# Cross-attention and a routed expert layer on one core: the logits' place, two routing passes, and the bias products

## The chip, the cores and the metric

The kernel runs on one core of a Trainium2 chip. Its engines are TensorE (PE, whose weight loads the profile lists as PEld), VectorE (DVE), ScalarE (ACT), GpSimd (POOL) and SyncE (SP, which issues most transfers). The metric is the device time of one launch in microseconds (us). The kernel before took 1293.47 us, the median of three runs from 1292.24 to 1295.87.

## The reference, cut to what matters

```python
# x (16, 512, 256), ctx (16, 1601, 256), mask (16, 512, 1601); fp32
def attention(q, keys, values, mask):
    Q, K, V = q @ Wq + bq, keys @ Wk + bk, values @ Wv + bv
    scores = einsum('bik,bjk->bij', Q, K) / sqrt(256)
    probs = softmax(where(mask == 0, -inf, scores))
    return layernorm(einsum('bij,bjk->bik', probs, V)) * ln_gamma + ln_beta

def experts(x):                               # 8192 tokens, 8 experts, capacity 1024 each
    gates = softmax(x @ wg)
    e = argmax(gates)                         # one expert for each token
    pos = cumulative count of earlier tokens with the same e
    keep = pos < 1024
    slot = e * 1024 + clip(pos, 0, 1023)
    disp[slot] += x * keep                    # scatter into (8, 1024, 256)
    h = relu(disp @ w1[e] + b1[e])            # hidden size 1024
    eo = h @ w2[e] + b2[e]
    return eo[slot] * gate_of_the_chosen * keep

x = x + attention(layernorm(x), ctx, ctx, mask)
x = x + experts(layernorm(x))
```

The place of a token in its expert needs the count of all tokens before it, so the 16 batches are routed in order.

## The kernel before, in words

**Arithmetic.** A product in fp32 is made of three: each operand is split into a high and a low part, and PE forms high x high, low x high and high x low (lines 930 to 932 and 1348 to 1350). A high part is ScalarE's copy of a PSUM bank or a loaded tile; the low part is a subtraction by DVE (attention's own operands) or POOL (the context's rows and the experts' weights).

**Attention.** A batch has 4 tiles of 128 queries; a tile is a step t, and t % 4 is called its quarter r. The software pipeline runs t from FIRST_STEP = -4 to LAST_STEP = 68. In its first half a step makes four score chunks of 402 keys of tile t. Between them PE turns (transposes) attn of tile t - 2 and the four parts of probs of tile t - 1. The second half forms the value of tile t - 2 and probs x context of tile t - 1 (outp, j = 0 to 13). It also holds the next batch's own work: in quarter 1 the transposed normalised tokens (xn), in quarter 2 the query product (qk), in quarter 3 the product that counts places for the batch before (places). Last of all it turns the normalised row of tile t - 3 (xn2) and multiplies it with wg (the logits).

**The turn banks.** All transposes and small products go through three PSUM banks in rotation. The list TURNS, which turn_groups writes step by step, gives each group its number, and number modulo 3 is its bank. turn_bank lets PE write a bank only when its last group has been read: by ScalarE's copy (evac) and, for the kinds in READ_BY_DVE, by DVE's low part too. Where a group stands in the list so sets whose readers it waits for.

**DVE and POOL.** In a step DVE makes the low parts as the turns come, between them the residual row (x1) and its statistics, then the max over the scores (L780). Behind it stand the value's statistics and the row's normalisation (normalise, L713). In quarter 3 it also finds the best expert of the finished batch (router, five parts), the places, and the statistics of the tokens of a later batch (token_stats; its last part, shiftx, is L696). shiftx waits for POOL's rstdx (L443), behind which POOL splits a part of the context (low_part, L434).

**Start and hand-over.** At the start PE makes products of the weights and biases (L946 to L956), with wq_t and wk_t in the mask's buffer, before the first tokens are turned. At the end POOL scatters the rows of a batch into slots in DRAM by indirect transfers (L488), one each for a tile; the last batch's four go out together. Then it makes w1_lo and w2_lo of the first expert (L499, L501).

**Experts.** Each of 8 experts takes two groups of 512 slots. The rows are loaded (L1198), normalised by DVE (L1338), turned (L1380), split and multiplied with eight hidden blocks of w1 (hps) and then w2 (acc).

Nothing reorders instructions: each engine runs the code of its block in the order written, and semaphores hold it.

## Time and profile before

| | value |
|---|---|
| median of three runs | 1293.47 us |
| the profiled execution's own time | 1294.21 us |
| its span in the profile | 1292.4 us |
| PE busy | 1235.4 us, 96% |
| DVE, ScalarE, POOL busy | 978.5, 758.2 and 564.5 us |
| attention, then the hand-over, then the experts | up to about 889, to 908.5, to the end |

The span is the time from the first to the last record of one profiled execution. Busy time is a sum over instructions, an average over stages of unlike kinds, so the questions are asked of single steps: what PE waits for there and what stands behind the wait. In a timeline a row is an instruction or a run of equal ones, with its start, its length and, in brackets, the idle time before it and who ended it. Neighbouring products overlap, so what one adds to the time is the distance from its start to the next one's.

### The profile page before, as it was taken

What the parts mean: (1) busy time and instruction counts of PE and PEld (TensorE: products, weight loads), DVE (VectorE), ACT (ScalarE), POOL (GpSimd) and SP (SyncE); (2) the same over time, 40 slices, a digit from 0 to 9 for tenths busy, and PEclk for the clock granted to TensorE, in tenths of its full rate; (3) what the DMA queues carried; (4) which work ended last, traced back from release to release, by engine and by line L of the source; (5) the groups of instructions that cost most, each with busy time, mean ns of one, the idle gap of its engine ahead of it and who ended that gap; (6) DMA issues with size and microseconds to landing.
All of it is one profiled execution on the core that took longest, in us unless ns stands there. A gap on an engine that the chain in (4) does not pass through costs nothing.

```text
span 1292.4 us, 23725 instructions
## 1 busy us (share of the span) xinstructions
PE 1235.4 (96%) x8625; PEld 1166.0 (90%) x8625; DVE 978.5 (76%) x2376; ACT 758.2 (59%) x1431; POOL 564.5 (44%) x548
## 2 busy tenths in 40 slices
PE   6899999999999999999999999992999999999997
PEld 5899999999999999999999999992899999999996
DVE  4678887888878887888778887864687687777774
ACT  5677776777777676777777776660234334334331
POOL 3243445444544435444453445426064255345342
PEclk9899999999999999999999999995899999999999
DMA  6967635436345364462644525422231231231200
GB/s 200 297 206 233 222 109 196 174 130 215 129 168 198 102 232 144 142 219 78 225 151 156 200 98 184 139 88 93 70 114 51 93 115 65 83 127 66 74 30 13
DMA packets 96964, 181.93 MB, mean 141 GB/s; under 512 B 8880, under 2 KB 76822, under 8 KB 96720
## 3 DMA queue, kind: packets, MB, share of 16 engines
q1 hardware_dynamic: 90704, 166.31, 38.3%
q0 software_dynamic: 6144, 14.09, 2.9%
q8 instruction: 70, 1.15, 0.4%
q14 instruction: 46, 0.38, 0.1%
HBM read 149.38 MB, written 33.82 MB: 142 GB/s over the span
## 4 chain that ended last, share of the span: by engine, by line
PE 79%; ACT 10%; DVE 6%; issue 2%; DMA 1%; POOL 1%; SPq 0%; POOLq 0%; DVEq 0%; ACTq 0%
PE scores L930 7%; PE turn L984 7%; PE scores L932 6%; PE scores L931 6%; PE hps L1348 5%; PE acc L1348 5%; PE hps L1349 5%; PE hps L1350 5%; PE acc L1349 5%; PE acc L1350 5%; PE outp L932 4%; PE outp L930 4%; PE outp L931 4%; ACT probs L605 4%; PE turn L1097 2%
## 5 line engine op out<-in xcount | busy, mean ns | idle before, releaser
L930 PE MATMUL outp<-ctx_hi,probsT_hi 128*128 128x256 f32 (+1 forms) x832 | 240.4, 289 | 0.0
L932 PE MATMUL outp<-ctx_hi,probsT_lo 128*128 128x256 f32 (+1 forms) x832 | 233.2, 280 | 0.0
L931 PE MATMUL outp<-ctx_lo,probsT_hi 128*128 128x256 f32 (+1 forms) x832 | 232.7, 280 | 0.0
L1262 ACT ACTIVATE hid_hi<-hid 128x512 fp32r<-128x512 f32 x128 | 81.0, 633 | 237.2 <-DVE hid L1310 237.2
L930 PE MATMUL scores<-ctxT_hi,qkT_hi 128*128 128x402 f32 x512 | 199.1, 389 | 6.9 <-DVE rowmax L780 5.3
L655 DVE TENSOR_TENSOR probsT_lo<-turn,probsT_hi 128x512 fp32r<-128x512 f32 (+1 forms) x256 | 149.8, 585 | 45.9 <-ACT probsT_hi L511 43.3
L931 PE MATMUL scores<-ctxT_lo,qkT_hi 128*128 128x402 f32 x512 | 177.9, 347 | 0.0
L932 PE MATMUL scores<-ctxT_hi,qkT_lo 128*128 128x402 f32 x512 | 177.9, 347 | 0.0
L511 ACT ACTIVATE probsT_hi<-turn 128x512 fp32r<-128x512 f32 (+1 forms) x256 | 131.4, 514 | 70.3 <-PE turn L984 61.1
L1310 DVE TENSOR_SCALAR hid<-hps,room 128x512 f32<-128x512 f32 x128 | 95.7, 748 | 86.3 <-PE hps L1350 85.8
L930 PEld LDWEIGHTS outp<-ctx_hi,probsT_hi 128*128 128x128 f32 (+1 forms) x832 | 156.8, 188 | 0.7
L931 PEld LDWEIGHTS outp<-ctx_lo,probsT_hi 128*128 128x128 f32 (+1 forms) x832 | 156.7, 188 | 0.7
L932 PEld LDWEIGHTS outp<-ctx_hi,probsT_lo 128*128 128x128 f32 (+1 forms) x832 | 156.1, 188 | 0.0
L450 POOL TENSOR_TENSOR row<-ve,halves 128x1 f32<-128x1 f32 x64 | 35.9, 561 | 263.0 <-DVE ve L766 262.9
L1348 PE MATMUL acc<-ctx_hi,hid_hi 128*128 128x256 f32 x512 | 146.8, 287 | 1.0 <-DVE hid_lo L1315 0.9
L1349 PE MATMUL acc<-ctx_lo,hid_hi 128*128 128x256 f32 x512 | 144.1, 281 | 0.0
L1350 PE MATMUL acc<-ctx_hi,hid_lo 128*128 128x256 f32 x512 | 143.5, 280 | 0.0
L605 ACT ACTIVATE probs<-probs,negmax 128x1608 f32<-128x1608 f32 x64 | 104.9, 1639 | 48.2 <-DVE negmax L790 48.2
L984 PE MATMUL turn<-ident,probs 128*128 128x128 f32 (+1 forms) x832 | 132.8, 273 | 0.3 <-DVE probsT_lo L655 0.3
L465 POOL TENSOR_TENSOR rstd<-ve,halves 128x1 f32<-128x1 f32 x64 | 46.2, 722 | 177.4 <-DVE ve L810 177.4
L543 ACT ACTIVATE mask_neg<-mask_in,masked 128x804 bf16<-128x804 uint32 (+1 forms) x128 | 122.3, 956 | 0.0
L434 POOL TENSOR_TENSOR ctx_lo<-ctx_lo_raw,ctx_hi 128x768 fp32r<-128x768 f32 (+2 forms) x48 | 114.9, 2395 | 3.9 <-ACT ctx_hi L526 3.4
(160 smaller groups left out, 3322.3 us busy)
## 6 DMA issues: line engine op xcount, KB each, us to landing
mask_in<-in_mask_BxSxS_ik SPq DMA_DIRECT2D x64, 800.5 KB, 4.4
ctxT_lo_raw<-in_ctx_1024T SPq DMA_DIRECT2D x32, 804.0 KB, 7.1
room<-in_L_ffn_w SPq DMA_DIRECT2D x16, 1024.0 KB, 5.6
ctx_lo_raw<-in_ctx SPq DMA_DIRECT2D x16, 640.0 KB, 7.4
slots<-blank SPq DMA_DIRECT2D x8, 1040.0 KB, 9.7
rows<-slots SPq DMA_DIRECT2D x16, 520.0 KB, 3.4
room<-in_x SPq DMA_DIRECT2D x16, 512.0 KB, 9.5
ctx_lo_raw<-in_ctx SPq DMA_DIRECT2D x16, 512.0 KB
```

The source lines that it names most:

```text
L434: last = g.tensor_tensor(out=ctx_lo[par][:, j0:full, :], in0=ctx_raw[par][:, j0:full, :], in1=ctx_hi[par][:, j0:full, :].bitcast(F32), op= ...
L511: a.activation(out, in_, kw.pop("func", ACT.Copy), **kw).then_inc(S["turn_evac"], 1)
L543: made = a.activation(mask_neg[:, k0:k1], mask_in[:, k0:k1].bitcast(U32), ACT.Relu, bias=masked[:], scale=-MASKED)
L605: a.activation(probs[:], probs[:], ACT.Exp, bias=negmax[:, t % 2:t % 2 + 1], accum_out=rowsum[:, t % 2:t % 2 + 1]).then_inc(S["exp_done"], 1)
L655: ins = TT(out=out, in0=psum, in1=hi.bitcast(F32), op=ALU.subtract)
L930: mm(out, w_hi, m_hi, start=first, stop=False)
L931: mm(out, w_hi, m_lo, start=False, stop=False)
L932: return mm(out, w_lo, m_hi, start=False, stop=last)
L984: last = nc.tensor.transpose(bank[0:n, o:o + P], probs[:, j * P:j * P + n], ident[:])
L1348: mm(out, w_hi, m_hi, start=first, stop=False)
L1349: mm(out, w_hi, m_lo, start=False, stop=False)
L1350: return mm(out, w_lo, m_hi, start=False, stop=last)
```

## The change

The row of a tile is now normalised at the end of its step on DVE, and turned in the next step's first half, right behind attn's turn (row_turn, tile t - 4). The logits' product follows after the second chunk (logits_product). ScalarE's copies move with them. This holds for the first 61 tiles; the last three keep the old place. The last batch is routed in two passes: an early one, at step EARLY_STEP = 66, counts and scatters its first three tiles, and a second one, at step 67, the last tile. Batch 14's four scatters now go out together in step 64.

Of the bias products, those with bq that make qbias go behind the first xn turn, the others behind the first query product; wq_t and wk_t move from the mask's buffer to the rows' and SP's wait before an early mask load goes. ScalarE and DVE keep the order that these need: the first batch's key bias comes behind its first max, and the sums for it and the second batch's token statistics and normalisation move into step 0. The statistics of the tokens are spread over quarters 2 and 3. DVE makes w1_lo and w2_lo in place of POOL, and in the experts' first block PE waits for the low parts of the rows one at a time.

From the second piece on, the diff has eight spaces of indentation taken off.

```diff
...
+EARLY_STEP = NT + 2
+def routed_late(n):
+    return 0 <= n < NT - 3
+def routed_last(n):
+    return NT - 3 <= n < NT
+def router_pass(t):
+    if t == EARLY_STEP:
+        return NB
+    if t % QT == 3 and batch_ok(t // QT - 1):
+        return t // QT + (t > EARLY_STEP)
+    return 0
 def turn_groups(t):
     out = []
     b, r = t // QT + 1, t % QT
     if tile_ok(t - 2):
         out.append(("attn", t - 2, 0))
-    if tile_ok(t - 1):
-        out += [("probs", t - 1, c) for c in range(NC)]
+    if routed_late(t - 4):
+        out.append(("xn2", t - 4, 0))
+    for c in range(NC):
+        if c == 1 and routed_late(t - 4):
+            out.append(("logits", t - 4, 0))
+        if tile_ok(t - 1):
+            out.append(("probs", t - 1, c))
     if tile_ok(t - 2):
         out.append(("value", t - 2, 0))
     if batch_ok(b):
         if r == 1:
             out += [("xn", b, 0), ("xn", b, 1)]
+        if t == FIRST_STEP + 1:
+            out.append(("qbias", 0, 0))
         if r == 2:
             out += [("qk", b, 0), ("qk", b, 1)]
-    if batch_ok(b - 2) and r == 3:
-        out.append(("places", b - 2, 0))
-    if tile_ok(t - 3):
-        out += [("xn2", t - 3, 0), ("logits", t - 3, 0)]
+        if t == FIRST_STEP + 2:
+            out.append(("biases", 0, 0))
+    if router_pass(t) and t != EARLY_STEP:
+        out.append(("places", b - 2, 1 if b - 2 == NB - 1 else 0))
+    if routed_last(t - 3):
+        out.append(("xn2", t - 3, 0))
+    if t == EARLY_STEP:
+        out.append(("places", NB - 1, 0))
+    if routed_last(t - 3):
+        out.append(("logits", t - 3, 0))
     return out
 BANKS = 3
-SETUP_TURNS = [("setup", 0, 0), ("setup", 0, 1), ("product", 0, 0), ("biases", 0, 0)]
-READ_BY_DVE = ("product", "biases", "probs", "attn", "xn", "qk", "value", "places")
-NOT_BY_ACT = ("biases", "value", "places")
+SETUP_TURNS = [("setup", 0, 0), ("setup", 0, 1), ("product", 0, 0)]
+READ_BY_DVE = ("product", "qbias", "biases", "probs", "attn", "xn", "qk", "value", "places")
+NOT_BY_ACT = ("qbias", "biases", "value", "places")
...
-wq_t, wk_t = (mask_in[:, n * KT * D:(n + 1) * KT * D].bitcast(F32).rearrange("p (k n) -> p k n", k=KT)
-              for n in range(2))
...
+wq_t, wk_t = (row[n][:].rearrange("p i w -> p (i w)")[:, 0:KT * D].rearrange("p (k n) -> p k n", k=KT)
+              for n in range(2))
...
-            if t == -1:
-                sp.wait_ge(S["turn_full"], TURN_NO[("biases", 0, 0)] + 1)
...
-        if t == FIRST_STEP:
+        if t in (FIRST_STEP, 0):
             token_rstd(at, 1)
-        if t == FIRST_STEP:
+        if t == FIRST_STEP + 1:
...
-            if r == 0:
+            if r == 0 and b - 2 < NB - 1:
...
-            for i in range(QT) if b - 2 == NB - 1 else SCATTERED[r]:
...
+            if b == NB:
+                scatter(k, range(QT) if r == 0 else ())
+            elif b < NB:
+                scatter(k, SCATTERED[r])
+        if t in (EARLY_STEP, LAST_STEP):
+            early = t == EARLY_STEP
+            pool.wait_ge(S["token_set"], NB)
+            pool.wait_ge(S["slot_ready"], NB if early else NB + 1)
+            pool.wait_ge(S["gate_done"], NB if early else NB + 1)
+            scatter((NB - 1) % 2, range(QT - 1) if early else (QT - 1,))
...
+    def scatter(k, tiles):
+        for i in tiles:
+            g.indirect_dma_start(
...
-    pool.wait_ge(W["w1_hi_set"], HB)
-    g.tensor_tensor(out=w1_lo, in0=w1_in, in1=w1_hi.bitcast(F32), op=ALU.subtract).then_inc(W["w1_lo_set"], HB)
-    pool.wait_ge(W["w2_hi_set"], HB)
-    g.tensor_tensor(out=w2_lo, in0=w2_in, in1=w2_hi.bitcast(F32), op=ALU.subtract).then_inc(W["w2_lo_set"], HB)
...
+    def logits_copy(at, n):
+        g = ("logits", n, 0)
+        if n % QT == 0 and n > 0:
+            act.wait_ge(S["below_set"], n // QT)
+        if at.t == EARLY_STEP:
+            act.wait_ge(S["below_set"], NB)
+        evac(at, g, at.t, 1, logits[:, n % QT, :], turn[TURN_NO[g] % BANKS][:, 0:EXPERTS])
...
+        if routed_late(t - 4):
+            row_turned(at, t - 4)
         for c in range(NC):
+            if c == 1 and routed_late(t - 4):
+                logits_copy(at, t - 4)
...
+            if b >= 0:
+                kb_sums(b + 1, 0, 2)
+        if t == 0:
+            kb_sums(0, 0, QT)
...
-        if batch_ok(b + 1) and r == 0 and t > FIRST_STEP:
+        if batch_ok(b + 1) and r == 0 and t > 0:
             tokens_norm(at)
...
+        if t == FIRST_STEP + 2:
+            act.wait_ge(S["turn_low"], SPLITS[("qbias", 0, 0)] + 1)
...
-        if tile_ok(t - 3):
...
+        if t == FIRST_STEP + 2:
+            act.wait_ge(S["weights_in"], 32)
+            a.activation(wv_hi[:], wv[:], ACT.Copy).then_inc(S["wv_hi_set"], 1)
+        if routed_last(t - 3):
+            row_turned(at, t - 3)
+        if t == 0:
+            tokens_norm(at)
         if batch_ok(b + 1) and r == 1:
             ctxT_high(at, (b + 1) % 2, 0)
...
+            ctxT_high(at, (b + 1) % 2, 1)
...
-        if tile_ok(t - 3):
...
-        if batch_ok(b + 1) and r == 1:
-            ctxT_high(at, (b + 1) % 2, 1)
+        if routed_last(t - 3):
+            logits_copy(at, t - 3)
...
-        stats = batch_ok(b + 2) and r == 3
+        stats = batch_ok(b + 2) and r == 3 and b >= 0
+        first_stats = batch_ok(b + 2) and r == 2 and b >= 0
...
-        router(at, 0)
...
-        router(at, 1)
-        if stats:
-            token_stats(at, 0, 2)
+        if t != EARLY_STEP:
+            router(at, 0)
...
-        router(at, 2)
-        if stats:
-            token_stats(at, 1, 2)
+        if t != EARLY_STEP:
+            router(at, 1)
+        if first_stats or stats:
+            token_stats(at, 0 if first_stats else 2, 2)
...
-        router(at, 3)
-        if stats:
-            token_stats(at, 2, 2)
+        if first_stats or stats:
+            token_stats(at, 1 if first_stats else 3, 2)
+        if t != EARLY_STEP:
+            router(at, 2)
...
-        router(at, 4)
-        if stats:
-            token_stats(at, 3, 2)
-        if tile_ok(t) and r == 0:
-            dve.wait_ge(S["kb_sum_set"], at.count(lambda t: QT * (t // QT + 1)))
-            TS(kb16[b % 2][:], kb_sum[:], bqk[:], SCALE, ALU.add, ALU.mult).then_inc(S["kb_set"], 1)
+        if t != EARLY_STEP:
+            router(at, 3)
+            router(at, 4)
+        else:
+            for part in range(3):
+                router(at, part)
+        if tile_ok(t) and r == 0 and t > 0:
+            key_bias(at)
+        if t == 0:
+            dve.wait_ge(S["wv_lo_set"], 1)
...
+            if t == 0:
+                key_bias(at)
...
+        if t == 0:
+            for i in range(QT):
+                token_stats(at, i, 1)
+            token_moments(at, 1)
+            token_shift(at, 1)
+        if routed_last(t - 3):
             normalise(at)
+        if t == EARLY_STEP:
+            for part in (3, 4):
+                router(at, part)
...
+        if routed_late(t - 3):
+            normalise(at)
...
+        if router_pass(t):
             places(at)
+        if t == NT:
+            dve.wait_ge(W["w1_hi_set"], HB)
+            TT(out=w1_lo, in0=w1_in, in1=w1_hi.bitcast(F32), op=ALU.subtract).then_inc(W["w1_lo_set"], HB)
...
     def places(at):
+        n, k, last = router_pass(at.t), (at.batch - 1) % 2, at.batch - 1 == NB - 1
+        g = ("places", at.batch - 1, 1 if n > NB else 0)
+        i0, i1 = (0, QT) if not last else (QT - 1, QT) if n > NB else (0, QT - 1)
...
-    dve.wait_ge(S["turn_full"], TURN_NO[("biases", 0, 0)] + 1)
-    v.tensor_copy(qbias[:], turn[0][:, 0:KT])
...
+    dve.wait_ge(W["w2_hi_set"], HB)
+    dve.wait_ge(scatter_done[(NB - 1) % 2], 16 * NT // 2)
+    TT(out=w2_lo, in0=w2_in, in1=w2_hi.bitcast(F32), op=ALU.subtract).then_inc(W["w2_lo_set"], HB)
...
+    def qbias_product(at):
+        bank = turn_bank(at, ("qbias", 0, 0), at.t, QT)
...
+    def kbias_product(at):
+        pe.wait_ge(S["setup_done"], 1)
+        bank = turn_bank(at, ("biases", 0, 0), at.t, QT)
...
+    def row_turn(at, n):
+        pe.wait_ge(S["xn2_done"], n + 1)
+        bank = turn_bank(at, ("xn2", n, 0), at.t, 1)
+        for k in range(KT):
+            last = nc.tensor.transpose(bank[:, k * P:k * P + P], xn2[:, k * P:k * P + P], ident[:])
+        last.then_inc(S["turn_full"], 1)
+    def logits_product(at, n):
+        pe.wait_ge(S["turn_evac"], at.count(nth(EVACS, ("xn2", n, 0), at.t)))
+        bank = turn_bank(at, ("logits", n, 0), at.t, 1)
+        for k in range(KT):
+            last = mm(bank[:, 0:EXPERTS], xn2T[:, k, :], wg[:, k, :], start=(k == 0), stop=(k == KT - 1))
+        last.then_inc(S["turn_full"], 1)
...
+            if c == 0 and routed_late(t - 4):
+                row_turn(at, t - 4)
+            if c == 1 and routed_late(t - 4):
+                logits_product(at, t - 4)
...
+        if t == FIRST_STEP + 1:
+            qbias_product(at)
...
+        if t == FIRST_STEP + 2:
+            kbias_product(at)
+        if router_pass(t) and t != EARLY_STEP:
+            places_product(at)
+        if routed_last(t - 3):
+            row_turn(at, t - 3)
+        if t == EARLY_STEP:
+            places_product(at)
...
+        if routed_last(t - 3):
+            logits_product(at, t - 3)
...
-            if hb == 0:
-                pe.wait_ge(S["x_lo"], at.count(lambda n: KT * (n // HB + 1)))
...
+                if hb == 0:
+                    pe.wait_ge(S["x_lo"], at.count(lambda n: KT * (n // HB) + k + 1))
...
```

**PE, quarter 0.** The first half of a quarter 0 step, before. turn0 to turn2 are the three banks; attn, probs and xn2 are transposed (xn2 is the row, xn2T its transpose). The pair of logits' products has just gone, ahead of the step.

```order
L1043 MATMUL turn1<-ident,attn 128x128 [waits turn_low,attn_ready]
L1043 MATMUL turn1<-ident,attn 128x128
L984 MATMUL turn2<-ident,probs 128x128 [waits turn_evac,exp_done]
L984 MATMUL turn2<-ident,probs 128x128 x3
L930 MATMUL scores<-ctxT_hi0,qkT_hi0 128x402
L931 MATMUL scores<-ctxT_lo0,qkT_hi0 128x402
L932 MATMUL scores<-ctxT_hi0,qkT_lo0 128x402
L930 MATMUL scores<-ctxT_hi0,qkT_hi0 128x402
L931 MATMUL scores<-ctxT_lo0,qkT_hi0 128x402
L932 MATMUL scores<-ctxT_hi0,qkT_lo0 128x402
L984 MATMUL turn0<-ident,probs 128x128 [waits turn_evac]
L984 MATMUL turn0<-ident,probs 128x128 x3
```

In the changed kernel, the same place in the batch whose attn goes to turn1, as above; the two rows of that turn stand just ahead of these.

```order
L1179 MATMUL turn2<-ident,xn2 128x128 [waits turn_low,xn2_done]
L1179 MATMUL turn2<-ident,xn2 128x128
L1104 MATMUL turn0<-ident,probs 128x128 [waits turn_low,exp_done]
L1104 MATMUL turn0<-ident,probs 128x128 x3
L1041 MATMUL scores<-ctxT_hi1,qkT_hi1 128x402
L1042 MATMUL scores<-ctxT_lo1,qkT_hi1 128x402
L1043 MATMUL scores<-ctxT_hi1,qkT_lo1 128x402
L1041 MATMUL scores<-ctxT_hi1,qkT_hi1 128x402
L1042 MATMUL scores<-ctxT_lo1,qkT_hi1 128x402
L1043 MATMUL scores<-ctxT_hi1,qkT_lo1 128x402
L1187 MATMUL turn1<-wg,xn2T 128x8 [waits turn_low,turn_evac]
L1187 MATMUL turn1<-wg,xn2T 128x8
```

The row's turn and the logits have come into the first half. Before, turn1 is written next by the third probs turn; now by the logits, one score chunk (six products) after the first probs turn, with a wait for turn_low, the low part of attn.

**DVE, the end of quarter 3 and the start of quarter 0.** Before; slotf and slot0 are the places, gsum the gates' sum, shiftx the tokens' shift, rsum the softmax's 1 / sum.

```order
L875 TENSOR_TENSOR slotf<-base,place 128x4 [waits base_set]
L878 TENSOR_TENSOR slot0<-slotf,over 128x4 [waits part_set,over_set]
L880 TENSOR_REDUCE gsum<-gates 128x4 [waits gates_done]
L882 RECIPROCAL row0<-gsum 128x4 [waits gsum_set]
L696 SCALAR_TENSOR_TENSOR shiftx<-mvx,rstdx 128x4 [waits rstdx]
L721 RECIPROCAL rsum<-rowsum 128x1 [waits exp_done]
L655 TENSOR_TENSOR attnT_lo<-turn1,attnT_hi 128x256 [waits turn_evac]
L655 TENSOR_TENSOR probsT_lo<-turn2,probsT_hi 128x512 [waits turn_evac]
```

After:

```order
L990 TENSOR_TENSOR slotf<-base,place 128x4 [waits base_set]
L993 TENSOR_TENSOR slot1<-slotf,over 128x4 [waits part_set,over_set]
L951 TENSOR_REDUCE gsum<-gates 128x4 [waits gates_done]
L953 RECIPROCAL row1<-gsum 128x4 [waits gsum_set]
L757 SCALAR_TENSOR_TENSOR shiftx<-mvx,rstdx 128x4 [waits rstdx]
L788 RECIPROCAL rsum<-rowsum 128x1 [waits exp_done]
L716 TENSOR_TENSOR attnT_lo<-turn1,attnT_hi 128x256 [waits turn_evac]
L716 TENSOR_TENSOR probsT_lo<-turn0,probsT_hi 128x512 [waits turn_evac]
```

The order is the same: shiftx, with its wait for POOL's rstdx, stands ahead of attn's low part in both. Only the banks have new numbers.

**POOL, the end of attention.** Before, from the third scatter of batch 14 on; row and slot with the number 1 are the last batch's.

```order
L488 DMA slots<-row0,slot0 8192x260
L450 TENSOR_TENSOR row1<-ve2,halves 128x1 [waits var2]
L488 DMA slots<-row0,slot0 8192x260
L488 DMA slots<-row1,slot1 8192x260 [waits gate_done,token_set,slot_ready,consts]
L488 DMA slots<-row1,slot1 8192x260 x3
L499 TENSOR_TENSOR ctxT_lo0<-room,ctxT_hi0 128x2x1024 [waits w1_hi_set]
L501 TENSOR_TENSOR ctx_lo0<-room,ctx_hi0 128x2048 [waits w2_hi_set]
```

After:

```order
L479 DMA slots<-row0,slot0 8192x260 [waits gate_done,token_set,slot_ready,consts]
L479 DMA slots<-row0,slot0 8192x260 x3
L489 TENSOR_TENSOR row1<-ve2,halves 128x1 [waits var2]
L504 TENSOR_TENSOR rstd1<-ve1,halves 128x1 [waits var1]
L489 TENSOR_TENSOR row1<-ve2,halves 128x1 [waits var2]
L479 DMA slots<-row1,slot1 8192x260 [waits gate_done,slot_ready,token_set]
L479 DMA slots<-row1,slot1 8192x260 x2
L479 DMA slots<-row1,slot1 8192x260 [waits gate_done,slot_ready,token_set]
```

Batch 14's four scatters stand together ahead of the last two steps' small operations, three of the last batch's go out in a first set and one alone in a second, and the two subtractions are gone from POOL.

## Rows read from the trace of the kernel before

**Rows 1.** Busy us, share of the span and instructions of each engine.

```profile
PE 1235.4 (96%) x8625; PEld 1166.0 (90%) x8625; DVE 978.5 (76%) x2376; ACT 758.2 (59%) x1431; POOL 564.5 (44%) x548
```

**Rows 2.** PE's waits: line, releaser, us in total, times, longest us.

```profile
PE turn L1097 <- ACT xn2T L511: 6.0, 21, 0.5
...
PE scores L930 <- DVE qkT_lo L657: 1.6, 1, 1.6
```

**Rows 3.** Stretch, us; busy PE, PEld, DVE, ACT, POOL; PE clock, DMA share, GB/s.

```profile
487.62:500.42 12.80, 12.51 (x97) 12.08 (x97) 9.96 (x38) 9.04 (x21) 5.32 (x7) 1.00 0.28 95
500.42:512.78 12.36, 12.29 (x92) 11.90 (x92) 11.10 (x34) 10.30 (x21) 6.18 (x6) 1.00 0.42 150
```

**Rows 4.** PE in a quiet quarter: start, us, instruction, [idle before <-releaser].

```profile
472.39 0.51 PE L1097 MATMUL turn<-wg,xn2T 128*128 128x8 f32 x4
472.76 0.43 PE L930 MATMUL scores<-ctxT_hi,qkT_hi 128*128 128x402 f32 x1
473.03 0.35 PE L931 MATMUL scores<-ctxT_lo,qkT_hi 128*128 128x402 f32 x1
473.21 0.35 PE L932 MATMUL scores<-ctxT_hi,qkT_lo 128*128 128x402 f32 x1
...
473.95 0.38 PE L1043 MATMUL turn<-ident,attn 128*128 128x128 f32 x2
474.17 0.38 PE L984 MATMUL turn<-ident,probs 128*128 128x128 f32 x2
```

**Rows 5.** PE across a step boundary that waits.

```profile
499.38 0.28 PE L932 MATMUL outp<-ctx_hi,probsT_lo 65*128 65x256 f32 x1
499.95 0.61 PE L1097 MATMUL turn<-wg,xn2T 128*128 128x8 f32 x4 [0.29 <-ACT xn2T L511]
...
503.37 0.60 PE L984 MATMUL turn<-ident,probs 128*128 128x128 f32 x4
```

**Rows 6.** DVE, in three stretches of the same two batches.

```profile
483.76 1.83 DVE L703 TENSOR_TENSOR ctxT_lo<-ctxT_lo_raw,ctxT_hi 128x1608 fp32r<-128x1608 f32 x1
...
495.68 1.81 DVE L780 CUSTOM_DVE_ANT_0 probs<-scores,mask_neg 128x1608 f32<-128x1608 f32 x1
...
501.47 2.70 DVE L696 SCALAR_TENSOR_TENSOR shiftx<-mvx,rstdx 128x4 f32<-128x4 f32 x1
...
504.17 0.40 DVE L655 TENSOR_TENSOR attnT_lo<-turn,attnT_hi 128x256 fp32r<-128x256 f32 x1
```

**Rows 7.** POOL there; and line 696: min/median/max ns, from first to last us.

```profile
501.23 2.93 POOL L434 TENSOR_TENSOR ctx_lo<-ctx_lo_raw,ctx_hi 128x1280 fp32r<-128x1280 f32 x1
...
L696 DVE SCALAR_TENSOR_TENSOR shiftx<-mvx,rstdx x16: 165/2704/2871, 10.2 to 766.1; 128x4 f32<-128x4 f32 x16
```

**Rows 8.** Two us at the end of attention, columns as in rows 3.

```profile
876.00:877.00 1.00, 0.44 (x2) 0.20 (x2) 0.09 (x1) 0.41 (x2) 0.69 (x1) 1.00 0.10 31
877.00:878.00 1.00, 0.61 (x4) 0.62 (x5) 0.96 (x3) 0.00 (x0) 0.00 (x0) 0.91 0.13 41
```

**Rows 9.** PE at the start.

```profile
13.10 1.71 PE L952 MATMUL turn<-bq,mask_in 128*128 128x1 f32 x8
...
17.36 1.91 PE L1011 MATMUL turn<-ident,room 128*128 128x128 f32 x8
...
37.01 0.70 PE L930 MATMUL scores<-ctxT_hi,qkT_hi 128*128 128x402 f32 x1 [5.30 <-DVE rowmax L780]
37.51 0.54 PE L931 MATMUL scores<-ctxT_lo,qkT_hi 128*128 128x402 f32 x1
```

**Rows 10.** POOL, DVE and PE at the hand-over to the experts.

```profile
894.67 0.97 POOL L488 DMA_INDIRECT slots<-row,slot  x1 [0.30 <-issue]
...
900.11 4.50 POOL L501 TENSOR_TENSOR ctx_lo<-room,ctx_hi 128x2048 fp32r<-128x2048 f32 x1
...
900.47 4.30 DVE L1338 TENSOR_SCALAR xn<-rows 128x256 f32<-128x256 f32 x1 [10.43 <-DMA rows<-slots]
...
908.54 0.79 PE L1348 MATMUL hps<-xT_hi,ctxT_hi 128*128 128x512 f32 x1 [1.41 <-DVE xT_lo L1303]
```

More of the change, by code:

```diff
@@ L877, in places @@
-                dve.wait_ge(S["part_set"], at.count(nbatch))
-                TT(out=slot[k][:], in0=slotf[:], in1=over[:], op=ALU.add).then_inc(S["slot_ready"], 1)
-                dve.wait_ge(S["gates_done"], at.count(nbatch))
-                v.tensor_reduce(gsum[:], gates[:], AX.X, ALU.add).then_inc(S["gsum_set"], 1)
-                dve.wait_ge(S["gsum_set"], at.count(nbatch))
-                v.reciprocal(row[k][:, :, D + 2], gsum[:]).then_inc(S["gate_done"], 1)
+                if not last:
+                    if at.batch - 1 > 0:
+                        dve.wait_ge(S["token_next"], n - 1)
+                    v.tensor_copy(row[k][:, :, D + 3], token[:]).then_inc(S["token_set"], 1)
+                    dve.wait_ge(S["added_set"], n)
+                    TT(out=count[:], in0=count[:], in1=added[:], op=ALU.add).then_inc(S["count_set"], 1)
@@ L884, in _ @@
+                dve.wait_ge(S["base_set"], n)
+                TT(out=slotf[:], in0=base[:], in1=place[:], op=ALU.add).then_inc(S["part_set"], 1)
+                dve.wait_ge(S["over_set"], n)
+                dve.wait_ge(S["part_set"], n)
+                TT(out=slot[k][:, i0:i1], in0=slotf[:, i0:i1], in1=over[:, i0:i1], op=ALU.add).then_inc(S["slot_ready"], 1)
+                if not last:
+                    gate(at, i0, i1)
             dve.wait_ge(S["consts"], 10)
```

163 lines of the change are left out of this document (81 added, 82 removed).

## The prediction, made before the changed kernel was run

> **What bounds the kernel now.** I read the page first: TensorE (PE) is busy for 1235.4 of 1292.4 us [rows 1], so only what leaves PE idle, or adds to PE, moves the end. Next the list of PE's waits: 21 short ones before the logits' products, 6.0 us in all and each for ScalarE's copy of the turned row, and single ones of up to 1.6 us that left the clock whole [rows 2]. Then the stretches of a batch's last step (quarter 3) and the next batch's first (quarter 0): 12.80 and 12.36 us, PE busy for 12.51 and 12.29 of them, at full clock [rows 3]. Every batch repeats them. I time this pair from the start S of its quarter 3 step (487.62).
>
> **Taking the logits out of the second half.** In a quiet step the four products with wg take 0.37 us (472.39 to 472.76). The first scores product behind them is followed after 0.27 us, the next one after 0.18: 0.09 us is the price of changing over. Two transposes of attn take 0.22 us (473.95 to 474.17) [rows 4]. In a step that waits, the stretch from the last product with the context (499.38) to the next scores product (500.42) is 1.04 us; such products are 0.12 us apart, so 0.92 us leaves that end [rows 5]. In the new order the two transposes and four products stand between the first score chunks, beside other transposes, for 0.22 + 0.37 us. A quarter 3 step shrinks from 12.80 to 12.80 - 0.92 - 0.22 + 0.59 - 0.09 = 12.16 us; a step that did not wait gains only the 0.09.
>
> **The wait that takes its place.** The turns share three banks. In the new order the logits take the bank of attn's turn, so PE needs VectorE's (DVE) low part of attn for them; in the old order that bank went to the third probs turn, more than a chunk later. In quarter 0 this low part is late: it ends at 504.57, because the four-column shiftx before it takes 2.70 us [rows 6]. It is held while GpSimd (POOL) splits part of the context, from 501.23 to 504.16; of 16 shiftx the least takes 165 ns, the median 2704 [rows 7]. Both still wait for the same rstdx, and POOL still goes straight on with its split, so the hold stays in all 14 batches that have it.
>
> When does it end in the new order? DVE's chain from the max reduction (495.68) to the end of attn's low part (504.57) keeps its instructions and its 8.89 us. Its start hangs on the fourth probs part, which PE's longer first half delays by 0.22 + 0.37 - 0.09 = 0.50 us; two statistics moved to quarter 2 give back about 0.1. So S + 8.06 becomes S + 8.46, and the low part is ready at S + 17.35. PE reaches its logits after the 12.16 us step, the 2.95 us that now lie between the step's start and the second probs turn (503.37) less 0.09, and 0.22 for the row: S + 15.24. That is a wait of 2.1 us and a semaphore's delay. Queued behind it on PE are the logits, three probs turns and two score chunks; ScalarE waits for the logits with the second probs copy behind, and DVE for that copy.
>
> The second probs turn started at S + 15.75; now at 17.41 + 0.37 = 17.78. What follows in quarter 0 was 12.36 - 2.95 = 9.41 us and loses the row's 0.22 and some 0.70 at its end: 8.49. The pair goes from 25.16 to 26.27: **+1.11 us, times 14 is +15.5**. The other 34 steps give 0.09 each: **-3**. Bounds of the wait: zero if shiftx got in before POOL (then the pair gains 1.06 us), and about 3 us if DVE's max comes a further us late.
>
> **What the clock makes of it.** ScalarE's copy of attn comes late there too (two sums stand before it), so PE will idle a little before attn's turn and for 2 us soon after, with mostly transposes between. The granted clock fell in the us from 877, when PE had been busy for 0.44 and 0.61 of two us [rows 8], and inside the wait of 5.30 us at the start, behind which a scores product took 0.54 us in place of 0.35 [rows 9]. The wait of 1.6 us [rows 2] left it. Mine lies between, nearer the first in kind. I take it to fall in 12 of the 14 batches, and each fall to cost 1.8 us: half speed over about 4 us (an estimate), in which products take some 1.6 to 2 times as long, part of it hidden in the wait. **+21.6**. Bounds 0 and 14 x 2.5 = 35. The Trainium skill (TensorE: Matmul & The Clock Gate, section "Why this matters for your kernels") warns of idle gaps longer than this one; by it the clock holds, this term is nothing and the sum 1298. The us from 877 speaks against it.
>
> **Start.** The bias products, 13.10 to 17.36, leave the way of the first transposes, so the first queries and scores come up to 4 us earlier; the products go into times in which PE now idles around the queries. The first max no longer stands behind the key bias, so the wait of 5.30 us before the second step's scores shrinks [rows 9]. But ScalarE now has the next batch's normalisation ahead of its first probs copies, and that waits for a shiftx behind the same kind of hold; PE's fourth turn waits in its place. I keep **-1.5** of it, near the end where one wait replaces another; bounds -5 and +2. The Trainium skill (SBUF, section "Who interferes with whom") says that an instruction of DVE with at most one SBUF input is not held by POOL; the first max is one, and by that this term would lie near -5 and the sum at 1316. No row here shows it.
>
> **Hand-over to the experts.** Before, the last of four scatters (0.97 us, and 0.30 between two) goes out at 894.67 after the last routing pass; POOL then splits w1 and w2, 4.50 us each, and DVE's first normalisation of the rows takes 4.30 us, held by the second [rows 10]. Now three scatters leave after an early pass, and only one follows the last: 3 x 1.27 = 3.8 us, of which queueing behind the early three and the four of batch 14, now issued together, take one back: -2.8. Both splits become DVE's, w1's in an idle stretch, w2's while the rows load: DVE split 1608 columns in 1.83 us [rows 6], so 2048 take some 2.3 (estimate), hidden; were they as slow as POOL's, 1 us would show. The hold goes: -3.9. The products may start with the first half of the turned rows, where PE waited 1.41 us [rows 10]: -0.8. Sum **-7.5**, bounds -9 and -4.
>
> **Sum.** The profiled execution took 1294.21 us, 1.8 over its span and 0.7 over the median of 1293.47. 1294.2 + 15.5 - 3 + 21.6 - 1.5 - 7.5 = 1319.3, say 1319 us: slower.
>
> **Rivals.**
> 1. *The wait comes, the clock holds*: 1319.3 - 21.6 = 1298 us. For it: rows 3 show full clock through small waits. Against: the us from 877.
> 2. *The wait doesn't come or is half as long*, the case on the other side. For it: all rests on 2 us in DVE's order, where a small shift counts 14 times. Against: the hold was the same in every batch. Without the wait: 1294.2 - 15 - 3 - 1.5 - 7.5 = 1267; with half of it and a steady clock 1282. It decides where the wait is under about 1.6 us.
> 3. *POOL gets ahead in quarter 2 too.* There DVE's split of 1608 columns (483.76) starts shortly before POOL's product with kbias could; the moved row normalisation takes 0.3 us of that lead. If POOL wins, the split comes late by such a hold, 2.7 us, and after 1.3 us of slack the next step's first probs turn waits 1.4: 14 x 1.4 = 20 more, 1339 us. Against: as I count it DVE keeps a lead of 0.15 us.
> 4. *The change doing less than it says*: were the logits still to wait for ScalarE, the 6 us would stay. Their copy is a chunk ahead; I give it no chance of its own.
>
> **Chances.** Forecast (1308 to 1329) 0.60; rival 1 (1294 to 1301) 0.14; rival 2 (1265 to 1290) 0.16; rival 3 (over 1329) 0.10. The range from 1284 to 1329 leaves out rival 3 and half of rival 2; the likeliest case's own range is 1308 to 1329. What a measurement can tell from no change is 0.3%, or 3.9 us: under 1289.6 is faster, over 1297.4 slower. Rival 1 falls on both sides of the latter: faster 0.17, same 0.08, slower 0.75.
>
> **What would show it.** Right: in PE's waits 14 of about 2 us before the logits' first product, all in quarter 0 and released by DVE's low part of attn; none for ScalarE's copy of the row; shiftx still at 2.7 us; a granted clock below full once in most batches; quiet steps 0.09 us shorter; the first expert products 7 to 8 us sooner, counted from the end of attention. Wrong: a quarter 0 step without a wait, a whole clock throughout, or waits at the queries' banks. More than I count at the start or the hand-over would lower the time by as much and not turn it.

## The result

The changed kernel took 1308.9 us, the median of four runs (1308.14 to 1310.08), beside 1294.67 us for the kernel before (four runs, 1292.24 to 1298.45). The ratio is 1.0106, with a 95% interval from 1.0082 to 1.0130: slower by 1.1%. The prediction said 1319 us, in a range from 1284 to 1329. The direction and the mechanism held; the size was 10 us too large.

The page of the changed kernel, its first part, answers to [rows 1]: PE is busy for as long as before, in a span that is 13.9 us longer (1306.3 against 1292.4). By this sum the time went into idle stretches of PE. The sum hides that the falls of the granted clock, seen below, add busy time too.

```profile
PE 1234.5 (94%) x8630; PEld 1164.4 (89%) x8630; DVE 989.9 (76%) x2387; ACT 761.9 (58%) x1432; POOL 579.0 (44%) x546
```

The list of PE's waits (line, releaser, us in total, times, longest us) names them. The 21 waits for the copy of the turned row [rows 2] are down to two, and a wait for DVE's low part of attn stands in their place, at the first product of the logits. Of its 16 cases 14 lie in quarter 0, 1.65 to 1.73 us each:

```profile
PE turn L1187 <- DVE attnT_lo L716: 24.8, 16, 1.7
PE xps L1522 <- DVE xn L1480: 8.8, 1, 8.8
...
PE turn L1179 <- DVE xn L779: 6.0, 2, 3.6
PE turn L1195 <- ACT attn L693: 4.1, 16, 0.6
PE scores L1041 <- DVE rowmax L851: 2.2, 1, 2.2
...
PE turn L1187 <- ACT xn2T L551: 0.8, 2, 0.5
```

Two pairs of quarter 3 and quarter 0, with the columns of [rows 3], the first with a whole clock and the second with a fall (the granted clock is 0.89 of full speed over the step):

```profile
549.60:561.79 12.19, 12.19 (x97) 12.01 (x96) 9.17 (x28) 8.50 (x17) 5.71 (x6) 1.00 0.30 101
561.79:575.94 14.15, 12.29 (x92) 11.55 (x91) 11.98 (x41) 10.48 (x24) 5.94 (x6) 1.00 0.28 94
493.92:506.13 12.21, 12.21 (x97) 12.03 (x96) 9.16 (x28) 8.52 (x17) 5.73 (x6) 1.00 0.30 100
506.13:522.00 15.87, 14.02 (x92) 13.22 (x91) 12.12 (x41) 10.61 (x25) 6.24 (x6) 0.89 0.27 92
```

Quarter 3 has lost its idle time and 0.6 us; quarter 0 is 1.8 us longer and has 1.86 us without work on PE. In the second pair the same work keeps PE busy for 14.02 us in place of 12.29. The wait itself, in PE's timeline and DVE's and POOL's of that step (start, us, instruction, idle before it and its releaser):

```profile
509.45 0.34 PE L1043 MATMUL scores<-ctxT_hi,qkT_lo 128*128 128x402 f32 x1
511.45 0.58 PE L1187 MATMUL turn<-wg,xn2T 128*128 128x8 f32 x4 [1.66 <-DVE attnT_lo L716]
511.88 0.99 PE L1104 MATMUL turn<-ident,probs 128*128 128x128 f32 x4
512.52 0.68 PE L1041 MATMUL scores<-ctxT_hi,qkT_hi 128*128 128x402 f32 x1
...
508.22 2.68 DVE L757 SCALAR_TENSOR_TENSOR shiftx<-mvx,rstdx 128x4 f32<-128x4 f32 x1
510.83 0.15 DVE L788 RECIPROCAL rsum<-rowsum 128x1 f32<-128x1 f32 x1
510.90 0.40 DVE L716 TENSOR_TENSOR attnT_lo<-turn,attnT_hi 128x256 fp32r<-128x256 f32 x1
...
507.98 2.91 POOL L466 TENSOR_TENSOR ctx_lo<-ctx_lo_raw,ctx_hi 128x1280 fp32r<-128x1280 f32 x1
```

PE is done with its second chunk at 509.8 and gets the bank when attn's low part ends at 511.3. That part stood behind the four-column shiftx, which ended with POOL's split, as before [rows 6, 7]. This is a batch with a fall: the scores product behind the wait takes 0.68 us, where it takes 0.43 in the quarter 0 whose clock stays whole (at 567.96).

Where the 13.9 us between the two profiled executions lie, by the starts of the same instructions in both (the lengths of steps are from one step's first scores product to the next one's; attention ends with the first turn of the experts' rows, xps, and the experts with their last scatter):

| Stretch | before | changed | difference |
|---|---|---|---|
| to the start of step 4 | 77.0 | 70.6 | -6.4 |
| 14 quarters 0, without the clock | 12.36 each | 13.97 to 14.31 | +26.2 |
| quarters 3 | 12.80 | 12.20 | -7.6 |
| quarters 1 and 2 | 12.9; 14.9 | 12.85; 14.8 | -2.3 |
| step 60 (quarter 0 of the last batch) | 12.02 | 13.37 | +1.35 |
| four falls of the clock, 1.6 us each | | | +6.4 |
| step 62 to the end of attention | 46.8 | 49.8 | +2.9 |
| from there to the experts' first product | 20.2 | 12.0 | -8.2 |
| the experts | 378.0 | 379.6 | +1.6 |

The last row can't be told from the spread between executions: it is 378.0 and 382.7 us in the two traces with the old code behind that point, and 379.1 to 383.1 in those with the new. The first row is in part of that kind too. In the profiled execution before, PE's first products with the tokens took 0.63 us each, and 0.40 in the trace of the kernel before with shiftx moved (below), whose code is the same up to there. Step 4 began at 73.6 us in that one. Of the 6.4 us some 3.3 may thus lie in the execution and not in the change.

### The profile page after: what moved, and what is told of

It reads as the page before. It is cut to its first block, busy times and chain, and to the rows that moved or that the text cites. A ratio compares the mean times of both kernels' runs of the same rounds, so it can differ in the third digit from the quotient of the medians.

```text
span 1306.3 us, 23752 instructions
## 1 busy us (share of the span) xinstructions
PE 1234.5 (94%) x8630; PEld 1164.4 (89%) x8630; DVE 989.9 (76%) x2387; ACT 761.9 (58%) x1432; POOL 579.0 (44%) x546
## 4 chain that ended last, share of the span: by engine, by line
PE 79%; DVE 13%; issue 4%; ACT 2%; POOL 1%; DMA 1%; SPq 0%; POOLq 0%; DVEq 0%; ACTq 0%
PE turn L1104 7%; PE scores L1041 6%; PE scores L1043 6%; PE scores L1042 6%; PE outp L1043 6%; PE outp L1041 6%; PE outp L1042 6%; PE acc L1490 4%; PE hps L1490 4%; PE hps L1491 4%; PE hps L1492 4%; PE acc L1491 4%; PE acc L1492 4%; DVE probs L851 2%; PE turn L1187 2%
## 5 line engine op out<-in xcount | busy, mean ns | idle before, releaser
L1041 PE MATMUL outp<-ctx_hi,probsT_hi 128*128 128x256 f32 (+1 forms) x832 | 236.6, 284 | 0.0
L1041 PE MATMUL scores<-ctxT_hi,qkT_hi 128*128 128x402 f32 x512 | 195.7, 382 | 3.1 <-DVE rowmax L851 2.2
L489 POOL TENSOR_TENSOR row<-ve,halves 128x1 f32<-128x1 f32 x64 | 36.0, 562 | 278.5 <-DVE ve L833 278.5
L1104 PE MATMUL turn<-ident,probs 128*128 128x128 f32 (+1 forms) x832 | 137.9, 280 | 2.2 <-ACT probs L666 1.5
L851 DVE CUSTOM_DVE_ANT_0 probs<-scores,mask_neg 128x1608 f32<-128x1608 f32 x64 | 116.7, 1823 | 4.7 <-PE scores L1043 4.6
L1371 POOL TENSOR_TENSOR ctxT_lo<-room,ctxT_hi 128x256 fp32r<-128x256 f32 x56 | 44.1, 787 | 162.3 <-ACT ctxT_hi L1410 162.1
```

Source lines behind the costliest of these rows:

```text
L851: v.tensor_tensor_reduce(out=probs[:].rearrange("p (c w) -> p c w", c=NC), in0=scores[:, :, 0:CW], in1=mask_neg[:].rearrange("p (c w) -> p ...
L1041: mm(out, w_hi, m_hi, start=first, stop=False)
L1104: last = nc.tensor.transpose(bank[0:n, o:o + P], probs[:, j * P:j * P + n], ident[:])
```

## The experiments

**The wait's root.** In the changed kernel shiftx alone is moved, behind the residual row in quarter 0:

```diff
                         op0=ALU.mult, op1=ALU.add).then_inc(S["x1_done"], 1)
+                if batch_ok(b + 1) and r == 0 and t > 0:
+                    token_shift(at, 1)
...
-                if stats:
-                    token_shift(at, 2)
```

> The changed kernel with one move: shiftx of the next batches goes from the end of quarter 3 to quarter 0, behind the residual row and ahead of the second low part of probs. Theory: the 14 waits of 1.86 us before the logits' first product come from shiftx, held for 2.68 us by POOL's split; without it attn's low part is done at 2.8 us of the step, before PE asks for it at 3.1, so the waits go, quarter 0 shrinks from 14.15-14.31 to about 12.4 us, the clock stays whole, and the time is 1308.9 - 14 x 1.86 - 4 x 1.6 = 1276 us. Rival: POOL's split holds whatever DVE instruction stands there, so the hold passes on to attn's low part, the waits stay and the time is 1309 us.

Measured: 1275.68 us (ratio to the kernel before 0.9845, 0.9818 to 0.9873), 33 us less than the changed kernel. DVE and POOL in a quarter 0:

```profile
489.40 0.42 DVE L716 TENSOR_TENSOR attnT_lo<-turn,attnT_hi 128x256 fp32r<-128x256 f32 x1
490.27 0.69 DVE L716 TENSOR_TENSOR probsT_lo<-turn,probsT_hi 128x512 fp32r<-128x512 f32 x1 [0.45 <-ACT probsT_hi L551]
490.88 1.21 DVE L805 SCALAR_TENSOR_TENSOR row<-scaled,rstd,xres 128x256 f32<-128x256 f32 x1
492.02 0.15 DVE L757 SCALAR_TENSOR_TENSOR shiftx<-mvx,rstdx 128x4 f32<-128x4 f32 x1
...
488.89 2.92 POOL L466 TENSOR_TENSOR ctx_lo<-ctx_lo_raw,ctx_hi 128x1280 fp32r<-128x1280 f32 x1
```

shiftx takes 0.15 us. attn's low part runs unheld in the middle of the split (489.40 to 489.82); it reads one operand from PSUM and one from SBUF. The residual row reads more than one from SBUF and is held instead, to 492.1, where PE doesn't need it. By the Trainium skill (SBUF — State Buffer, section "Who interferes with whom") an instruction of DVE with at most one SBUF input, outside its two-port modes, does not contend with GpSimd; that is what separated the theory from the rival here, and the trace agrees. All 14 quarters 0 are 11.96 to 12.38 us, and the clock does not fall in one. Together with the next two runs this shows the root.

**The same move in the kernel before.**

> The kernel before with shiftx moved in the same way, nothing else. Theory: in the old order nothing on PE's way hangs on attn's low part so early, so the time stays at 1294 us within 2 us, and quarter 0 at 12.36. Rival: the hold costs the kernel before too, through the second probs turn or the row's chain behind it, and up to 0.3 us a batch come back: 1290 us.

Measured: 1296.75 us beside 1296.56 (ratio 1.0005, 0.9987 to 1.0024), quarter 0 at 12.35 to 12.37. The hold was there before and cost nothing. Only the order in which the banks are handed on made it count.

**The other parts without the new place.** The row's turn and the logits of all tiles go back:

```diff
 def routed_late(n):
-    return 0 <= n < NT - 3
+    return False
 def routed_last(n):
-    return NT - 3 <= n < NT
+    return 0 <= n < NT
```

> The changed kernel with the row's turn and the logits of all tiles in their old place in the second half; the start, the two passes and the hand-over stay as changed. Theory: only the new place costs, and the other parts bring what the two traces differ by at the start (-6.4 us) and from the end of attention (-5): quarter 0 at 12.36 us again, 1294 - 11.4 = 1283 us. Rival: the start's lead was only slack that the steps behind it take back, so no more than the hand-over remains: 1289 us.

Measured: 1286.21 us (0.9924, 0.9899 to 0.9950). Quarter 0 is 12.35 to 12.38 us again, the 21 short waits are back (5.4 us). The start and the hand-over are worth about 10 us by themselves, and the new place of the logits costs 22.7 us net. The theory holds, 3 us short: in its trace step 4 began at 71.6 us, a microsecond behind the changed kernel's, and the experts took 3.2 us more than in the trace of the kernel before, from which the 1294 and the 6.4 had been taken.

**How the clock's falls depend on the wait.** Dummy statistics of DVE go ahead of attn's low part in each quarter 0, three, then one, then two:

```diff
+                if batch_ok(b + 1) and r == 0 and t > 0:
+                    for i in range(3):
+                        v.bn_stats(pad[:, i, :], value[:])
                 if tile_ok(t - 2):
                     g = ("attn", t - 2, 0)
```

> The changed kernel with three dummy statistics of DVE, 1.0 us together, ahead of attn's low part in each quarter 0. Theory: PE's wait there is DVE's lateness one for one, so it grows from 1.86 to 2.86 us: +14 us. For the clock two theories: if a longer idle stretch makes the fall likelier, it falls in 8 to 14 of the batches in place of 4, +6 to +16 us more, 1329 to 1339 us; if the fall hangs only on where the wait lies and not on its length, it falls in 4 or 5 again and the time is 1323 us.

> The changed kernel with one dummy statistic (0.34 us) ahead of attn's low part in each quarter 0, a third of the earlier pad. The wait goes from 1.85 to about 2.2 us, the size that the prediction had. Theory: between 4 falls of the clock in 14 batches at 1.85 us and 14 at 2.8 us the count rises with the length of the wait: 8 to 14 falls, 14 x 0.34 = 4.8 us of wait and 4 to 10 falls more at 1.6 us each: 1320 to 1330 us. Rival: up to some length only where the wait lies decides, the falls stay at about one batch in three: 1314 us.

> The changed kernel with two dummy statistics (0.66 us together) ahead of attn's low part in each quarter 0. The profile's wait before the logits is 1.65 us without a pad (4 falls of the clock in 14 batches), about 2.0 with one (3 falls) and 2.6 with three (14 falls); with two it is 2.3. Theory: below a length of idle the falls depend on where the wait lies, above it each wait brings one, and 2.3 is below it: 2 to 6 falls, about 1309 + 9 + 0 = 1318 us. Rival: the count rises steadily with the length, half of the batches or more fall: 7 to 12 falls at 1.6 to 3 us, 1326 to 1345 us.

| Dummies | wait before the logits, us | falls in 14, profiled execution | quarter 0 whole; fallen, us | time, us |
|---|---|---|---|---|
| 0 | 1.65 | 4 | 14.2; 15.9 | 1308.9 |
| 1 | 2.0 | 3 | 14.6; 15.9 to 17.8 | 1313.38 |
| 2 | 2.3 | 14 | none; 16.2 to 18.2 | 1343.66 |
| 3 | 2.6 | 14 | none; 17.8 to 18.3 | 1356.8 |

The stretches of a quarter 0 with one dummy and with two (columns as above, each from its own kernel):

```profile
509.39:524.00 14.61, 12.44 (x92) 11.71 (x91) 12.43 (x42) 10.61 (x25) 6.23 (x6) 1.00 0.29 99
```

```profile
525.59:543.68 18.09, 15.59 (x92) 14.70 (x91) 12.77 (x43) 10.86 (x25) 6.25 (x7) 0.81 0.29 104
```

PE's busy time for the same 92 instructions goes from 12.44 to 15.59 us. So the count of falls does not rise steadily. From 1.65 to 2.0 us it stays at 3 or 4 (the rival of the second text), and at 2.3 us it is 14. There the theory of the third text fell, which expected 2 to 6, and its rival's count of 7 to 12 was passed too, though its time (1326 to 1345) was met. Besides, a fall costs more behind the longer waits: 1.6 us at 1.65; with two dummies 1.7 us in eight quarters and 3.3 in six (16.5 and 18.1, against 14.2 + 0.6 without a fall); with three about 2.9 in each. That is why three dummies took 1356.8 us, where the first text had the count (8 to 14) but 1329 to 1339 us.

These counts are each of one execution. Of the four with two dummies three took 1343 to 1346 us at a mean granted clock of 0.96, and one 1329.39 at 0.971: its falls were probably fewer or shorter, which no trace shows. So 14 of 14 is what the profiled execution showed and not a rule. What decides which batches fall at the shorter waits is open, and so is the part of the small idle time ahead of attn's turn and of the transposes between the two. In the changed kernel they lay three batches apart, in steps 12, 24, 36 and 48, and the waits there were no longer than the others.

**The start.** The first key bias goes ahead of the first max again:

```diff
-                if tile_ok(t) and r == 0 and t > 0:
+                if tile_ok(t) and r == 0:
                     key_bias(at)
...
-                    if t == 0:
-                        key_bias(at)
```

> The changed kernel with the first batch's key bias ahead of its first max again, on DVE; the bias products keep their new place. Theory: the step 0 max then waits for ScalarE's sums, and PE's wait before the second step's scores grows from 2.2 us towards the 5.3 of the kernel before: +2 to +3 us, 1311.5 us; from the first turn of tokens to the first quarter 0 of the next batch 57.6 us becomes 60. Rival: the lead comes from the bias products' new place alone, and this order costs under 0.5 us: 1309 us.

Measured: 1311.77 us, 2.9 more than the changed kernel. Its row in PE's waits:

```profile
PE scores L1038 <- DVE rowmax L851: 4.7, 1, 4.7
```

It was 2.2 us in the changed kernel and 5.3 before [rows 9]. From the first scores product to step 4 the trace has 51.0 us in place of 49.2. This order brings some 2 to 3 us of the start's lead. The rest fits the bias products' place: the first turn of tokens began at 12.9 to 13.4 us in every trace with the new place, at 15.7 and 17.4 in the two with the old one. Products put back by themselves were not tried.

**The hand-over.** POOL makes w1_lo and w2_lo again:

```diff
             ATTENTION.run(pool, step)
+            pool.wait_ge(W["w1_hi_set"], HB)
+            g.tensor_tensor(out=w1_lo, in0=w1_in, in1=w1_hi.bitcast(F32), op=ALU.subtract).then_inc(W["w1_lo_set"], HB)
...
```

> The changed kernel with the first expert's w1_lo and w2_lo made by POOL again, behind its last scatter. Theory: DVE's first normalisation of the rows is held by the second split (4.30 us before, 0.4 unheld), and what lies between the end of attention and the first product of the experts grows from 12.0 to 16 us or more: 1313 us. Rival: the scatter's arrival alone sets that stretch, as the last scatter leaves later than the splits take: within 0.5 us of 1309.

Measured: 1313.72 us. From the end of attention to the first product of the experts it is 15.8 us in place of 12.0: the hold costs 3.8, as the prediction had it (3.9). But the last steps are shorter, 48.3 us in place of 49.8: DVE's w1_lo had not been hidden. The net of the two is 2.3 us; the trace also has a fifth fall of the clock (1.6) and longer experts (1.6), so that the time of 1313 was met with their help.

**One routing pass.** EARLY_STEP is out of reach, one set of four scatters leaves after step 67:

```diff
-EARLY_STEP = NT + 2
+EARLY_STEP = -100
...
-                    scatter((NB - 1) % 2, range(QT - 1) if early else (QT - 1,))
+                    scatter((NB - 1) % 2, range(QT))
```

> The changed kernel with a single routing pass for the last batch and its four scatters together at the end. Theory: the early pass costs the last steps what it saves behind them: the stretch from step 62's scores to the end of attention goes from 49.8 back to 46.8 us (PE's wait for the row's normalisation from 3.6 to 1.2), the stretch behind it grows by the three scatters, 3 x 1.27 = 3.8 us, less what their landing hides: 1309 to 1310 us. Rival: the early pass is not the cause of the longer last steps: they stay at 49.8 and the time is 1312 us.

Measured: 1312.11 us, so the rival: the last steps stay at 49.7 us and the hand-over takes 15.0 in place of 12.0. The early pass brings 3 us and costs nothing. What lengthens the last steps stands in POOL's, DVE's and PE's timelines of the changed kernel:

```profile
892.81 2.53 POOL L479 DMA_INDIRECT slots<-row,slot  x1 [0.18 <-issue]
...
898.20 0.97 POOL L479 DMA_INDIRECT slots<-row,slot  x1 [0.30 <-issue]
899.19 0.58 POOL L489 TENSOR_TENSOR row<-ve,halves 128x1 f32<-128x1 f32 x1
...
892.14 2.28 DVE L920 TENSOR_TENSOR ctxT_lo<-room,ctxT_hi 128x2048 fp32r<-128x2048 f32 x1
...
899.88 0.41 DVE L779 TENSOR_SCALAR xn<-row,mv 128x256 f32<-128x256 f32 x1 [2.73 <-POOL row L489]
...
900.35 0.69 PE L1179 MATMUL turn<-ident,xn 128*128 128x128 f32 x2 [3.56 <-DVE xn L779]
```

The four scatters of batch 14 stand together ahead of the power (L489) that the row's normalisation needs, and the first of them takes 2.53 us in place of 1.04, because w1_lo on DVE runs beside it. With w1_lo back on POOL, in the run of the section on the hand-over, the same scatter took 1.04.

**Putting it together.** With shiftx behind the residual row come three smaller moves: attn's copy on ScalarE ahead of the last two sums, the copy of the token numbers ahead of the places' product, and w1_lo behind the attention on DVE.

```diff
-                if batch_ok(b + 1) and r == 3 and b >= 0:
-                    kb_sums(b + 1, 2, QT)
                 if tile_ok(t - 1):
...
                         .then_inc(S["attn_ready"], 1)
+                if batch_ok(b + 1) and r == 3 and b >= 0:
+                    kb_sums(b + 1, 2, QT)
...
+                if not last:
+                    if at.batch - 1 > 0:
+                        dve.wait_ge(S["token_next"], n - 1)
+                    v.tensor_copy(row[k][:, :, D + 3], token[:]).then_inc(S["token_set"], 1)
                 dve.wait_ge(S["turn_full"], at.count(nth(TURN_NO, g, at.t, QT)))
...
             ATTENTION.run(dve, step)
+            dve.wait_ge(W["w1_hi_set"], HB)
+            TT(out=w1_lo, in0=w1_in, in1=w1_hi.bitcast(F32), op=ALU.subtract).then_inc(W["w1_lo_set"], HB)
```

> The changed kernel with shiftx behind the residual row, and three smaller moves: ScalarE's copy of attn ahead of the last two sums of quarter 3 (PE's wait of 0.19 us before attn's turn goes: 14 x 0.2 = 2.8 us), the copy of the token numbers ahead of the places' product (in step 60 it is held for 2.79 us by POOL's split: 1.1 us), and w1_lo on DVE behind the attention in place of step 64 (1.5 us of the last steps). Theory: from 1275.7 us to 1270 us. Rival: PE's waits that go are replaced by those behind them (the probs turns wait for the same engines), and only the last steps' 1.5 us remain: 1274 us.

Measured: 1271.67 us (0.9817, 0.9795 to 0.9839), between the theory's 1270 and the rival's 1274. The first move works better than counted: quarter 0 is 11.96 to 11.99 us, 0.3 to 0.4 less. The other two give their gain back to a new hold, one on DVE and one on POOL:

```profile
796.25 2.70 DVE L977 TENSOR_TENSOR count<-count,added 128x8 f32<-128x8 f32 x1
...
870.63 2.29 DVE L1014 TENSOR_TENSOR ctxT_lo<-room,ctxT_hi 128x2048 fp32r<-128x2048 f32 x1
...
871.02 2.74 POOL L479 DMA_INDIRECT slots<-row,slot  x1 [0.30 <-issue]
```

In step 60 POOL's split now meets the sum of the counts, with two inputs from SBUF, and the wait is 1.1 us as before. Behind the attention w1_lo meets the last batch's third scatter, which takes 2.74 us in place of 0.97; the hand-over is 13.6 us in place of 11.9.

The last version puts w1_lo back into step 64 and spreads batch 14's scatters:

```diff
-                    if b == NB:
-                        scatter(k, range(QT) if r == 0 else ())
-                    elif b < NB:
+                    if b <= NB:
                         scatter(k, SCATTERED[r])
```

> The changed kernel with shiftx behind the residual row, attn's copy ahead of the sums, the token numbers' copy moved as before this run, w1_lo back in step 64, and batch 14's four scatters spread over steps 64, 65 and 66 as the kernel before had them. Theory: the last steps grew by 2.9 us because the four scatters, 1.27 us apart and the first held for 1.5 us by DVE's w1_lo, stand on POOL ahead of the row's power, for which DVE waits 2.7 us and PE 3.6; spread, the stretch from step 62's scores to the end of attention is 46.8 us again in place of 48.3 to 49.8, and with no w1_lo behind the attention no scatter of the last batch is held (2.74 us in place of 0.97 in the run before): 12 us to the first expert product. Time 1268 us. Rival: the stretch is longer because the last tiles' row turn and the second places product stand in it; it stays near 49.7 us and the time is 1271 us.

Measured: 1269.4 us (0.9790, 0.9771 to 0.9809), 2.1% under the kernel before and 3.0% under the changed one. The last steps take 47.8 us, two of the 2.9 back, and the hand-over 11.8; DVE waits 0.70 us for the power in place of 2.73. The scatters' place is the larger part of the last steps' growth. The 0.9 us that is left has no cause shown; with all logits in their old place and the scatters together, the last steps took 48.9 us, 0.9 less than in the changed kernel, so the change of place may be it.

## Why the prediction was right, and where not

- **What bounds, what leaves.** Right. The 21 waits went, quarter 3 came to 12.19 to 12.22 us (12.16 forecast), quarters 1 and 2 lost 0.05 and 0.12 us (0.09).
- **The wait in its place.** Right in place, releaser, cause and number: 14, all in quarter 0, for attn's low part, behind a shiftx of 2.68 us. It was shorter, 1.66 us for 2.1, and not because of DVE: attn's low part was ready 17.4 us behind the start of the quarter 3 step (17.35 in the sum). PE's second chunk ended at 15.87, where the sum had 15.24; ScalarE's late copy of attn, which the sum had not priced, is 0.2 of that in idle time. Quarters 0 and 3 together cost 18.6 us (15.5 forecast). Rivals 2 and 3 did not come: the wait was above the 1.6 us that rival 2 needed, though by little, and quarter 3 has no new wait. Step 60 was not in the sum: it has no shiftx, but the copy of the token numbers is held there in its stead, and it costs 1.35.

```profile
833.83 2.79 DVE L977 COPY row<-token 128x4 f32<-128x4 f32 x1
```

- **The clock.** This step failed. I had 12 falls at 1.8 us, +21.6; there were 4 at 1.6, +6.4. The price was close, the count was not. I had placed the wait between stretches that fell and one that did not, nearer the first. The pads show few falls up to 2.0 us and all 14 at 2.3; with 2.0 us, near the 2.1 that I had worked out, it would have been 3 falls. The bounds of 0 and 35 held. The rule that I set against it (the clock holds through gaps of this size) would have given 0, and fell too: the Trainium skill (TensorE: Matmul & The Clock Gate, section "Why this matters for your kernels") warns of longer gaps, and here gaps of 1.66 us brought four falls and gaps of 2.3 us one each time. The measurement decides.
- **The start.** Mis-sized: -6.4 us for -1.5, outside its bound of -5. Of this 0.9 is step 3, a quarter 3 step that the sum had among the pairs. The first max is indeed not held, and the wait that I expected in place of the removed one was 1.5 us (for the exponentials before the fourth turn), while the bias products' time came back almost whole. Against the other trace of the old code, in which step 4 began at 73.6 us, the gain is 3.1 us and inside the bounds; how much of the term's miss is the change's stays open between the two.
- **The hand-over.** Counted from the end of attention right (-8.2 for -7.5): the hold went (3.8 for 3.9), the early pass brought 3.0 (2.8). What failed is the step that called w1_lo hidden and batch 14's scatters together a small matter: the last steps grew by 2.9 us.
- **The sum.** The clock was put 15.2 us too high and the start's gain 4.9 too low; the other way go the pairs with step 60 (4.4), the last steps with the hand-over (2.2), the quiet steps (0.6) and the experts (1.6). Rival 1 (the wait comes, the clock holds) had no falls, and the measured 4 are nearer to that than to the forecast's 12, but the direction did not hang on it: without the falls it is 1302.5 us, still slower. That the time came within 10 us of the forecast is in part luck: with the clock and the start alone put right the sum would have been 1299 us, and what it had put too low elsewhere brought back 9.

## What to carry to other kernels

When a group is put into a ring of banks, look at whose readers the next three groups wait for; a reader that was late all along for nothing may now be on the path. Then ask what stands ahead of it on its engine. Here one line for four columns, moved by a few instructions, turned a 1.1% loss into a gain of 1.5% over the kernel before. The gain is that of the other parts (0.8% with the logits in their old place) and of the waits that had left; the same line moved in the kernel before was worth nothing.

For an instruction that meets a long split of the other engine, look first at its inputs in SBUF, in both directions. With two of them it was held in the cases shown; a copy with one was held too, so check a copy in the trace. Moving it away from the split is worth something only if what then meets it is not on the path either.

Don't interpolate the clock's falls from the length of one idle stretch. Price none and all, and keep both in the range; the count here was neither.

## What the runs showed of the hardware that was not expected

- Beside nearly the same work, idle stretches of PE of 2.3 us brought a fall of the granted clock in 14 of 14 places of the profiled execution, of 2.0 us in 3 and of 1.65 us in 4. The same 92 instructions then kept PE busy for 14.0 to 15.6 us in place of 12.3 to 12.4.
- A DVE copy of four columns with a single input in SBUF took 2.79 us beside POOL's split, while attn's low part, from PSUM and SBUF, ran through such a split in 0.42. No run here shows what sets the two apart. An indirect transfer that POOL writes took 2.5 to 2.7 us in place of 1.0 beside a DVE subtraction of two SBUF operands.
